# A two-layer transformer block on eight cores: the layer norm's inverse deviation per tile, with new instruction orders and a new table of PSUM banks

### What is the reference?

```python
def _layer(x, wqkv, qs, ksc, wo, lg, lb, w1, b1, w2, b2):
    q, k, v = jnp.split(shift_token(x) @ wqkv, 3, axis=-1)     # 8 heads of 64
    ...
    q, k = rotary_xpos(l2norm(q) * qs, l2norm(k) * ksc)
    o = local_attention(q, k, v)                               # windows of 128, own and previous
    x = x + o @ wo
    h = shift_token(x)
    mu = h.mean(-1, keepdims=True)
    var = h.var(-1, keepdims=True)
    h = (h - mu) / jnp.sqrt(var + 1e-05) * lg + lb
    a, g = jnp.split(h @ w1 + b1, 2, axis=-1)
    return x + (a * jax.nn.gelu(g, approximate=False)) @ w2 + b2

x = _layernorm(x + _L0_attn_ref(x, ...))
x = _layernorm(x + two_layers(x, ...))
```

### What was edited?

1. `inverse_std` works on one tile and not on a pair: one column of epsilon added and one column raised to the power, 16 times, where two columns were handled 8 times. `normed` of a tile waits for its own inverse deviation.
2. GpSimd's raising of the squared norms of q and k (`inverse_norms`, both in one operation of 16 columns) stays as it was.
3. The lists of all five engines have a new order, and the table of banks is new. Apart from `inverse_std` the calls are the same ones.

```diff
-    ... ("minus_half", 2 * H), ("eps", 2),
+    ... ("minus_half", 2 * H), ("eps", 1),
 BANK_OF = dict(
-    xT="3660701234700165",
-    q="2146206327666663",
-    k="0337344603625425",
...
-    hT="71314657",
-    wide="040476411010757243327717730153302031514216735406",
-    x="0741747074322132",
+    xT="3335167734026301",
+    q="4104240631717435",
+    k="3223123315622163",
...
+    hT="13334072",
+    wide="052127174262244147275037642025355450634101646416",
+    x="3462540262705773",
...
-        def inverse_std(f):
-            pool.wait_ge(dve_mv, f.second.done(1, 1))
-            pool.tensor_tensor(ve[:], mv[:, :, 1], eps[:], ALU.add).then_inc(pool_ve, 1)
-            pool.wait_ge(pool_ve, f.done(1, 1))
-            pool.tensor_tensor(rstd[:], ve[:], half[:, 0:2], ALU.pow).then_inc(pool_rstd, 1)
+        def inverse_std(g):
+            n = g.slot(2)
+            pool.wait_ge(dve_mv, g.done(1, 1))
+            pool.tensor_tensor(ve[:, n:n + 1], mv[:, n, 1:2], eps[:, 0:1], ALU.add).then_inc(pool_ve, 1)
+            pool.wait_ge(pool_ve, g.done(1, 1))
+            pool.tensor_tensor(rstd[:, n:n + 1], ve[:, n:n + 1], half[:, 0:1], ALU.pow).then_inc(pool_rstd, 1)
...
         def normed(g):
             n = g.slot(2)
-            dve.wait_ge(pool_rstd, g.g // 2 + 1)
+            dve.wait_ge(pool_rstd, g.done(1, 1))
```

More of the change, by code:

```diff
@@ L2032, in order_on_vector @@
     a.variance(2)
+    a.normed(1)
     t.k_cos(T(0))
     t.k_sin(T(0))
-    a.normed(1)
     t.norms(T(0), 1)
     t.norms(T(0), 0)
+    a.z_out(3)
     t.clip(T(0))
-    a.y_sum(3)
+    a.normed(2)
     a.least(4)
     t.x_low(T(1))
+    t.q_sin(T(0))
+    a.y_sum(3)
+    t.q_cos(T(0))
+    t.x_low(T(2))
     a.statistics(3)
-    t.q_sin(T(0))
-    t.q_cos(T(0))
-    a.inverse_sum(4)
-    a.normed(2)
-    a.variance(3)
-    a.v_out(1)
     t.k_cos(T(1))
     t.k_sin(T(1))
-    t.k_low(T(0))
-    t.norms(T(1), 1)
-    t.norms(T(1), 0)
-    t.q_low(T(0))
-    t.x_low(T(2))
-    t.clip(T(1))
-    a.normed(3)
+    t.q_sin(T(1))
+    a.variance(3)
+    t.norms(T(1), 0)
+    t.norms(T(1), 1)
+    a.v_out(1)
+    t.clip(T(1))
+    t.q_low(T(0))
+    t.k_low(T(0))
     a.least(5)
-    t.q_sin(T(1))
+    a.inverse_sum(4)
     t.q_cos(T(1))
@@ L2067, in order_on_vector @@
     t.least_of(T(0), 6)
-    a.z_out(4)
     t.least_of(T(0), 7)
     t.inverse_sums(T(0), 0)
+    t.weights_low("wo", 0, 0)
+    t.k_cos(T(2))
+    t.k_sin(T(2))
+    a.normed(3)
+    t.inverse_sums(T(0), 1)
+    t.k_low(T(1))
+    t.q_low(T(1))
+    t.q_sin(T(2))
+    t.q_cos(T(2))
+    a.z_out(4)
+    t.norms(T(2), 0)
     t.norms(T(2), 1)
-    t.k_cos(T(2))
+    t.least_of(T(1), 0)
+    t.clip(T(2))
+    t.least_of(T(1), 1)
+    t.least_of(T(1), 2)
     a.y_sum(4)
-    t.q_low(T(1))
-    t.k_low(T(1))
-    t.inverse_sums(T(0), 1)
-    t.k_sin(T(2))
-    t.q_sin(T(2))
-    t.least_of(T(1), 0)
-    t.least_of(T(1), 1)
-    t.q_cos(T(2))
-    t.least_of(T(1), 2)
-    t.norms(T(2), 0)
     t.x_low(T(3))
-    t.clip(T(2))
     t.least_of(T(1), 3)
+    a.statistics(4)
     t.least_of(T(1), 4)
@@ L2089, in order_on_vector @@
     t.least_of(T(1), 6)
-    a.statistics(4)
-    t.weights_low("wo", 0, 0)
+    t.o_low(T(0))
+    t.inverse_sums(T(1), 0)
     t.least_of(T(1), 7)
-    t.inverse_sums(T(1), 0)
-    a.variance(4)
-    t.o_low(T(0))
-    a.least(6)
+    t.q_low(T(2))
     t.k_cos(T(3))
     t.inverse_sums(T(1), 1)
+    t.k_sin(T(3))
     t.norms(T(3), 1)
-    t.q_low(T(2))
-    t.k_sin(T(3))
+    a.variance(4)
+    t.q_sin(T(3))
     t.norms(T(3), 0)
+    t.q_cos(T(3))
+    a.least(6)
+    a.least(7)
     t.k_low(T(2))
@@ L2123, in order_on_vector @@
-    a.inverse_sum(7)
+    a.variance(5)
     t.least_of(T(2), 7)
-    a.y_sum(5)
-    t.o_low(T(1))
-    t.k_cos(T(4))
-    a.z_out(6)
-    t.k_sin(T(4))
-    a.statistics(5)
-    t.q_low(T(3))
-    a.variance(5)
-    t.inverse_sums(T(2), 1)
-    t.k_low(T(3))
-    t.norms(T(4), 1)
-    a.normed(5)
-    t.q_sin(T(4))
-    t.norms(T(4), 0)
-    t.q_cos(T(4))
-    t.clip(T(4))
+    t.norms(T(4), 0)
+    t.q_sin(T(4))
+    t.q_cos(T(4))
+    a.normed(5)
+    a.z_out(6)
+    t.norms(T(4), 1)
+    t.inverse_sums(T(2), 1)
@@ L2141, in order_on_vector @@
+    t.q_low(T(3))
+    t.k_cos(T(4))
+    t.clip(T(4))
+    t.k_sin(T(4))
+    t.x_low(T(5))
+    t.k_low(T(3))
+    a.y_sum(6)
+    t.o_low(T(1))
+    a.z_out(7)
+    a.statistics(6)
     t.least_of(T(3), 0)
+    a.variance(6)
     t.least_of(T(3), 1)
-    a.y_sum(6)
-    a.statistics(6)
-    t.middle(T(1))
-    t.x_low(T(5))
-    a.variance(6)
     t.least_of(T(3), 2)
     t.least_of(T(3), 3)
+    a.y_sum(7)
+    t.statistics(T(0))
     t.least_of(T(3), 4)
-    a.z_out(7)
+    t.inverse_sums(T(3), 0)
@@ L2152, in order_on_vector @@
+    a.normed(6)
     t.least_of(T(3), 5)
     t.least_of(T(3), 6)
-    t.statistics(T(1))
-    t.inverse_sums(T(3), 0)
-    a.normed(6)
     t.least_of(T(3), 7)
-    a.y_sum(7)
+    t.k_cos(T(5))
+    a.statistics(7)
+    t.k_sin(T(5))
+    t.norms(T(5), 0)
+    t.norms(T(5), 1)
+    t.q_low(T(4))
+    t.middle(T(1))
+    a.variance(7)
     t.q_sin(T(5))
+    t.o_low(T(2))
     t.inverse_sums(T(3), 1)
-    t.q_low(T(4))
-    a.statistics(7)
-    t.q_cos(T(5))
-    a.variance(7)
-    t.norms(T(5), 0)
+    t.x_low(T(6))
@@ L2185, in order_on_vector @@
+    t.norms(T(6), 1)
+    t.inverse_sums(T(4), 0)
+    t.least_of(T(4), 7)
+    t.statistics(T(1))
+    t.k_cos(T(6))
+    t.norms(T(6), 0)
+    t.normed(T(0))
+    t.k_sin(T(6))
+    t.middle(T(2))
+    t.normed(T(1))
+    t.inverse_sums(T(4), 1)
+    t.q_low(T(5))
+    t.k_low(T(5))
+    t.clip(T(6))
     t.q_sin(T(6))
-    t.normed(T(0))
-    t.x_low(T(7))
     t.q_cos(T(6))
-    t.o_low(T(3))
-    t.normed(T(1))
-    t.q_low(T(5))
-    t.k_cos(T(6))
-    t.k_sin(T(6))
-    t.norms(T(6), 1)
@@ L2202, in order_on_vector @@
     t.least_of(T(5), 3)
-    t.h_low(Q(0))
-    t.least_of(T(5), 4)
-    t.least_of(T(5), 5)
-    t.statistics(T(2))
-    t.norms(T(7), 0)
-    t.inverse_sums(T(5), 0)
-    t.least_of(T(5), 6)
-    t.q_sin(T(7))
-    t.middle(T(3))
-    t.least_of(T(5), 7)
-    t.k_cos(T(7))
+    t.o_low(T(3))
+    t.w2_tail(0)
+    t.h_affine(Q(0))
+    t.least_of(T(5), 4)
+    t.q_sin(T(7))
+    t.statistics(T(2))
+    t.q_cos(T(7))
+    t.inverse_sums(T(5), 0)
+    t.least_of(T(5), 5)
+    t.h_low(Q(0))
+    t.middle(T(3))
+    t.least_of(T(5), 6)
+    t.least_of(T(5), 7)
+    t.normed(T(2))
+    t.norms(T(7), 1)
+    t.inverse_sums(T(5), 1)
+    t.k_cos(T(7))
+    t.q_low(T(6))
+    t.norms(T(7), 0)
+    t.clip(T(7))
+    t.gated(Q(0), 0)
+    t.o_low(T(4))
+    t.k_low(T(6))
     t.k_sin(T(7))
-    t.inverse_sums(T(5), 1)
-    t.q_cos(T(7))
-    t.q_low(T(6))
     t.statistics(T(3))
-    t.gated(Q(0), 0)
     t.gated(Q(0), 1)
-    t.k_low(T(6))
-    t.norms(T(7), 1)
+    t.middle(T(4))
     t.least_of(T(6), 0)
@@ L2257, in order_on_vector @@
     t.least_of(T(7), 2)
-    t.middle(T(5))
     t.least_of(T(7), 3)
-    t.x_new(T(0))
-    t.statistics(T(4))
+    t.gated(Q(1), 0)
     t.least_of(T(7), 4)
     t.least_of(T(7), 5)
+    t.x_new(T(0))
+    t.inverse_sums(T(7), 0)
     t.least_of(T(7), 6)
+    t.x_new(T(1))
+    t.least_of(T(7), 7)
     t.x_low(T(8))
-    t.least_of(T(7), 7)
-    t.inverse_sums(T(7), 0)
+    t.statistics(T(5))
+    t.gated_low(Q(1), 0)
+    t.normed(T(4))
     t.gated(Q(1), 1)
-    t.x_new(T(1))
-    t.statistics(T(5))
@@ L2301, in order_on_vector @@
-    t.least_of(T(8), 0)
     t.least_of(T(8), 1)
     t.least_of(T(8), 2)
+    t.least_of(T(8), 3)
     t.clip(T(9))
-    t.h_low(Q(2))
+    t.o_low(T(7))
+    t.statistics(T(6))
     t.k_cos(T(9))
-    t.least_of(T(8), 3)
-    t.o_low(T(7))
-    t.inverse_sums(T(8), 0)
-    t.least_of(T(8), 4)
-    t.x_new(T(2))
     t.k_sin(T(9))
     t.gated(Q(2), 0)
+    t.x_new(T(2))
+    t.least_of(T(8), 4)
     t.least_of(T(8), 5)
+    t.inverse_sums(T(8), 0)
+    t.middle(T(7))
     t.least_of(T(8), 6)
@@ L2365, in order_on_vector @@
+    t.norms(T(11), 1)
+    t.inverse_sums(T(9), 0)
+    t.norms(T(11), 0)
+    t.k_cos(T(11))
+    t.q_sin(T(11))
+    t.o_low(T(8))
+    t.x_new(T(4))
+    t.k_sin(T(11))
+    t.k_low(T(10))
+    t.q_low(T(10))
+    t.clip(T(11))
+    t.h_low(Q(3))
     t.least_of(T(10), 0)
@@ L2380, in order_on_vector @@
     t.inverse_sums(T(10), 0)
     t.least_of(T(10), 6)
-    t.gated(Q(3), 2)
+    t.statistics(T(8))
     t.least_of(T(10), 7)
-    t.q_low(T(11))
-    t.gated_low(Q(3), 1)
-    t.middle(T(8))
-    t.x_low(T(13))
-    t.norms(T(12), 1)
-    t.k_cos(T(12))
-    t.gated_low(Q(3), 2)
-    t.k_low(T(11))
-    t.k_sin(T(12))
-    t.gated(Q(3), 3)
+    t.k_cos(T(12))
+    t.norms(T(12), 1)
+    t.gated_low(Q(3), 2)
+    t.k_sin(T(12))
+    t.x_low(T(13))
+    t.k_low(T(11))
+    t.norms(T(12), 0)
+    t.clip(T(12))
@@ L2421, in order_on_vector @@
+    t.normed(T(9))
+    t.x_new(T(6))
+    t.q_low(T(12))
+    t.norms(T(13), 0)
+    t.x_low(T(14))
     t.k_low(T(12))
-    t.q_low(T(12))
-    t.statistics(T(9))
+    t.h_affine(Q(4))
+    t.clip(T(13))
```

(291 more changed lines are left out.)

1607 lines of the change are left out of this document (753 added, 854 removed).

### What does the profiler show before the change?

How to read it: one execution, slowest core, us unless ns; L and a number is a source line. 1 busy time by engine, 2 the same in 40 slices (tenths; PEclk the granted TensorE clock), 3 DMA queues, 4 the chain that set the end, 5 groups by cost and what they waited for, 6 DMA issues and landing times.

```text
span 347.7 us, 8263 instructions; the slowest of 8 cores (344.7 to 347.7 us)
## 1 busy us (share of the span) xinstructions
PE 332.1 (95%) x2788; PEld 293.5 (84%) x2788; DVE 272.2 (78%) x771; ACT 278.2 (80%) x662; POOL 249.7 (72%) x238
## 2 busy tenths in 40 slices
PE   8999989999999999899999999999999999999792
PEld 8658868978787988789899899888898899999792
DVE  0489989969989877867779977887858987586674
ACT  2475589989688999886999999999999899953440
POOL 2489879979999989695494777678988778611122
PEclk9999999999999999999999999999999999999999
DMA  6940601250133131010112001032422110000011
GB/s 161 293 148 1 146 2 33 68 146 10 30 101 90 41 91 41 1 41 0 39 62 71 3 0 32 9 92 57 120 68 63 40 39 1 10 10 23 17 47 46
DMA packets 12813, 19.91 MB, mean 57 GB/s; under 512 B 2290, under 2 KB 7524, under 8 KB 12644
## 3 DMA queue, kind: packets, MB, share of 16 engines
q1 hardware_dynamic: 12772, 19.39, 20.2%
HBM read 13.09 MB, written 1.05 MB: 41 GB/s over the span
## 4 chain that ended last, share of the span: by engine, by line
PE 64%; ACT 12%; DVE 9%; DMA 7%; issue 4%; SPq 2%; DVEq 1%; POOL 0%; POOLq 0%; ACTq 0%
PE p_pair L156 8%; PE p_pair L157 7%; PE p_pair L158 7%; ACT prob L882 4%; PE p_turn L156 4%; PE p_turn L157 3%; PE p_turn L158 3%; PE p_pair L1220 2%; DMA columns<-in_par 2%; PE p_mixed L156 2%; PE p_turn L1220 2%; DMA wqkv_as_it_came<-in_w_all 2%; PE p_mixed L157 2%; PE p_mixed L158 2%; PE p_values L156 2%
## 5 line engine op out<-in xcount | busy, mean ns | idle before, releaser
L882 ACT ACTIVATE prob<-prob,least 128x256 f32<-128x256 f32 (+1 forms) x128 | 62.2, 488 | 4.7 <-DVE least L1035 4.2
L759 POOL TENSOR_TENSOR inv_norm<-norm_clipped,minus_half 128x16 f32<-128x16 f32 x16 | 47.9, 2992 | 10.1 <-DVE norm_clipped L1012 9.9
L1035 DVE CUSTOM_DVE_ANT_0 prob<-p_pair,mask,inv_norm 128x256 f32<-128x256 f32 (+1 forms) x68 | 30.5, 460 | 7.1 <-PE p_mixed L1201 1.9
L793 POOL TENSOR_TENSOR mixed<-prob 128x256 f32<-128x256 f32 x28 | 21.2, 758 | 15.2 <-DVE rinv_second L1042 9.2
L1101 DVE TENSOR_TENSOR gT_l<-gated,gT_h 128x256 fp32r<-128x256 f32 (+1 forms) x48 | 28.0, 596 | 3.2 <-ACT gT_h L943 2.9
L943 ACT ACTIVATE gT_h<-gated 128x256 fp32r<-128x256 f32 (+1 forms) x48 | 19.7, 415 | 12.5 <-DVE gated L1094 6.4
L156 PE MATMUL p_pair<-hT_h,w_h 128*128 128x256 f32 (+1 forms) x100 | 29.2, 292 | 0.0
L158 PE MATMUL p_pair<-hT_h,w_l 128*128 128x256 f32 (+1 forms) x100 | 28.2, 282 | 0.0
L157 PE MATMUL p_pair<-hT_l,w_h 128*128 128x256 f32 (+1 forms) x100 | 28.2, 282 | 0.0
L764 POOL TENSOR_TENSOR q_rot<-q_rot,q_sin 128x512 f32<-128x512 f32 x16 | 20.7, 1292 | 8.9 <-DVE q_rot L987 8.8
L882 ACT ACTIVATION_READ_ACCUMULATOR prob<-prob,least 128x1 f32 x128 | 24.4, 191 | 0.0
(11 more groups left out here) (383 smaller groups left out, 1431.3 us busy)
## 6 DMA issues: line engine op xcount, KB each, us to landing
v_prev_first<-v_own_first SPq DMA_DIRECT2D x32, 128.0 KB, 2.4
wqkv_as_it_came<-in_w_all SPq DMA_DIRECT2D x6, 512.0 KB, 5.2
w_as_it_came<-in_w_all SPq DMA_DIRECT2D x4, 704.0 KB, 6.0
w_as_it_came<-in_w_all SPq DMA_DIRECT2D x2, 640.0 KB, 4.3
x_rows<-in_x SPq DMA_DIRECT2D x4, 256.0 KB, 6.1
rope_tab<-in_tab_base SPq DMA_DIRECT2D x1, 1024.0 KB, 8.6
wo_as_it_came<-in_w_all SPq DMA_DIRECT2D x2, 512.0 KB, 8.3
rope_tab<-in_tab_base SPq DMA_DIRECT2D x2, 512.0 KB, 4.1
```

Source lines behind the costliest of these rows:

```text
L759: pool.tensor_tensor(r[:, t.slot(2)], rt[:], half[:], ALU.pow).then_inc(pool_r, 1)
L793: pool.tensor_tensor(mixed[:, heads], prob[:, heads, P - own:P - own + D], prob[:, heads, own + D:own + P], ALU.add).then_inc(pool_mix, 1)
L882: act.activation(prob[:, h, cols], prob[:, h, cols], ACT.Exp, bias=least[:, h:h + 1], scale=-1.0, accum_out=rsum[:, h:h + 1]).then_inc(act ...
L1035: dve.tensor_tensor_reduce(prob[:, h, cols], bank(("even", "odd")[h % 2], 2 * a.g + h // 4)[:, c0 + cols.start:c0 + cols.stop], mask[:, a. ...
```

### How long did it take before?

| what | us |
|---|---|
| median of 3 runs (lowest, highest) | 349.44 (348.89, 349.76) |
| the profiled execution's own time | 349.51 |
| its span on the slowest core (range over the cores) | 347.7 (344.7 to 347.7) |
| TensorE matmuls busy | 332.1 (95%) |
| ScalarE busy | 278.2 (80%) |
| VectorE busy | 272.2 (78%) |
| GpSimd busy | 249.7 (72%) |
| TensorE's share of the chain that ended last | 64% |

### What was expected?

The prediction took TensorE to bound the kernel: 349.4 us less about 1.4 from the order and the saved wait, plus 0.5 for GpSimd, given as 348.6 us, range 345.6 to 351.9.

### Faster or slower?

New time over old: 1.0053, so slower.

The changed kernel took 351.43 us (median of 7 runs, 350.12 to 352.49) against 349.44 us before (median of 7, 348.75 to 350.36): ratio 1.0053, 95% interval 1.0027 to 1.0078. It is slower by about 2 us, where 348.6 us and a small gain were forecast.

The account below looks back on a forecast made before the run.

Parts of the forecast that it names:

- TensorE bounds; about 9 us of gaps can be won back; the products are the same.: TensorE, whole kernel: busy 332.07 of 347.70 us, 15.6 idle, 6.3 of them tail; about 9 us recoverable by a new order.
- GpSimd gets 4.7 us more, of which 0.5 us show.: GpSimd's inverse deviation: sixteen single tiles 11.9 us against 7.2 for eight pairs; mostly in idle time, 0.5 us added.
- The new order and the saved wait gain 1.4 us, so 348.6 us.: All lists and VectorE's wait for the inverse deviation: order and wait together save about 1.4 us from 349.4.
- The tail of TensorE's list turns Q(6) early and gives cover; around Q(7) nothing differs.: End of TensorE's list: Q(6) ahead of T(14)'s output and T(15)'s values covers its normalisation chain; no separate size.
- Slower if GpSimd comes late with k's rows or the probabilities, or if banks and orders open gaps in TensorE: 351.8 us.: Strongest way to slower: fuller GpSimd late, new TensorE gaps, two or three more of 1 us; chance of slower 0.28.

### Why was the prediction wrong?

The forecast was 348.6 us, a gain of 0.8 us; the kernel took 351.43, 2.0 us more than before (ratio 1.0053, 1.0027 to 1.0078). The main cause is one transfer issued late. In SyncE's new list the copy that brings V's rows to the other half of the partitions for T(1) stands behind the shift of T(0)'s rows and behind the 704 KB of the second half of w1. It left at 69.3 us where it had left at 52.2 and took 6.2 us to land where it had taken 2.3. TensorE came to the values of T(1) before that, and stood idle for 0.9 to 3.2 us on the eight cores; on two of the four with the longest waits it then ran for some 3 us at a granted clock of 0.5, 1.2 GHz for 2.4. In SyncE's lists, before and after:

```
before                              after
load_weights("w1", 0, 0)            copy_v(T(0))
copy_v(T(0))                        load_weights("w1", 0, 0)
load_shared()                       shift_rows(T(0))
copy_v(T(1))                        load_weights("w1", 0, 1)
first_row(T(1))                     copy_v(T(1))
refill_tables(0)                    first_row(T(1))
shift_rows(T(0))                    copy_v(T(2))
load_weights("w1", 0, 1)            ...
copy_v(T(2))
```

With that one call moved ahead again the wait was gone, the clock stayed at 1.00 and the mean span of the cores at full clock fell from 346.8 to 344.5 us (58 spans; 346.0 for the kernel before); the one whole time of that kernel is 349.37 us. With the same call moved back in the otherwise unchanged kernel before, TensorE waited 7.7 us and the mean span rose by 9.7 us, to 355.7.

- **"TensorE bounds; about 9 us of gaps can be won back; the products are the same."** Right, and it was the right lens: the matmuls stayed 2788, busy 330.9 us for 332.1, and TensorE was idle 18.7 us for 15.6.
- **"GpSimd gets 4.7 us more, of which 0.5 us show."** Right in the busy time (4.8 us by the durations); the 0.5 us are too small for 20 spans to tell from nothing. The per-tile operations measured 0.192 + 0.560 us, 12.0 us in all for 7.2. Put into the kernel before with its old orders, they raised GpSimd's busy time from 250.0 to 254.2 us on the same core and the mean span from 346.0 to 346.5 us.
- **"The new order and the saved wait gain 1.4 us, so 348.6 us."** The term failed as it stood, since the late copy is part of the new order; the rest of it was of the right sign. With the copy of T(1) early, the new kernel's mean span is 1.5 us under that of the kernel before, GpSimd's part included, where the sum had a net gain of about 0.9 (its terms add up to 348.5 us). New orders and new banks are in this together. They are worth it only with the operation per tile: with the early copy and pairs put back, the first tile's normalisation moved down to the second's, the mean span is 348.0 us, 3.4 us above the same kernel with tiles. The granted clock makes more than half of that (an estimate): TensorE's gaps near 140 and 160 us were 1.8 us for 1.5 and 1.6, and behind one or both the clock fell to 0.5 for some 3 us on all four profiled cores with pairs and on none with tiles.
- **"The tail of TensorE's list turns Q(6) early and gives cover; around Q(7) nothing differs."** The wait for the low part of h stayed at 1.5 us for 1.6 before, at Q(7), as said. Whether the earlier transpose of Q(6) gave anything was not measured.
- **"Slower if GpSimd comes late with k's rows or the probabilities, or if banks and orders open gaps in TensorE: 351.8 us."** The time is nearly that, the mechanism is not, so this nearness is luck. The gap was opened by SyncE, an engine of which the prediction read no row. This is the step that failed: of the five new lists only the end of TensorE's was weighed, and the sum took the order as one term drawn from TensorE's gaps. The full diff of SyncE's list showed `copy_v(T(1))` falling from a place ahead of the shift of T(0)'s rows to one behind `load_weights("w1", 0, 1)`, and the trace before had all that was needed: the same copy issued at 52.2 us, the w1 half at 68.5, the values of T(1) at 67.8 us, and, for the copy of T(2) right behind that w1 half, 5.5 us from issue to landing for 2.3 of the copy of T(1).

Why the loss in the metric (2.0 us) is larger than in the mean core (0.8 us): the metric is the slowest core, and the wait is unequal. In each neighbouring pair one core got its 704 KB later, 6.5 to 7.7 us after issue for 5.3 to 5.9: core 0 had the w1 half landing 7.7 us after issue and waited 3.2 us, core 1 had 5.6 and 1.0. Over all executions the slower core of a pair had a mean span of 348.4 us and the faster 345.2; before it was 346.6 and 345.4; with the copy early 345.6 and 343.5. Why neighbours get it unequally is not shown. The Trainium skill, "HBM Reference", section "Specifications (TRN2)", says that the two NeuronCores of a domain share its bandwidth; no run here loads one core alone, so none tests whether that is the reason.

That the copy came after the w1 half and not beside it agrees with the Trainium skill, "DMA: Bandwidth & Descriptors", section "Queues, rings and completion order": descriptors are consumed in ring order on each DMA engine, and a transfer's semaphore increment lands only after earlier writes of that engine. By the trace of core 6 the 704 KB landed at 75.3 us and TensorE's wait for the copy ended at 76.4; the copy's two transfers took 6.2 us (median), where the median over the kernel is 2.4.

Open: why the two gaps near 140 and 160 us are longer with pairs, and how the kernel with the early copy stands against the kernel before in the metric, of which there is one execution at full clock (349.37 us against a median of 349.8). The 1.5 us by which the new orders with the early copy are ahead can in part be the clock as well: in the old orders it fell behind a gap of 1.6 us near 140 us on two of eight profiled cores of the kernel before and on three of four with the operation per tile. The new table of banks was not tried alone.

### What carries over to other kernels?

When a change brings new lists for all engines, read the queue that issues the transfers first: for each small transfer that a product needs, look for the large prefetch and the waits that now stand ahead of it, and compare its issue time in the old trace with the time at which its reader comes. A prefetch with tens of microseconds of slack should be issued behind such copies; here the w1 half was issued at 68 us and TensorE first read w1 at 129 us, though ScalarE, which rounds it, waited 1.1 us for it. In this kernel 5 us of added work on an engine busy 72% of the time were a lesser risk than one late copy of two times 128 KB: the first cost about 0.5 us, not clear of nothing, the second 2.3 us of the mean core. And where gaps of TensorE look alike, compare the granted clock behind them: gaps of 1.8 us for 1.5 and 1.6 came with a fall of the clock that cost more, by the estimate above, than the added length of the gaps.

### What did the runs show of the hardware?

- A wait can cost more than its length: four transposes took 1.12 us for 0.60 after TensorE had stood without a matmul from 73.7 to 76.4 us, with the granted clock at 0.50 in the stretch behind. It fell on cores 2 and 6 (waits of 2.3 and 2.8 us) and not on cores 0 and 4 (3.2 and 2.3 us), so it is not the length of the wait alone that decides; the executions of one kernel spread (core spans of 343.3 to 350.6 us in the changed kernel, 344.5 to 349.0 before). Two gaps of 1.8 us, some 18 to 20 us apart, were enough to bring the clock down behind one of them or both on eight of eight cores; gaps of 1.55 and 1.6 us at the same two places did so on none of eighteen.
- Neighbouring cores do not get the same 704 KB in the same time: it landed after 5.6 us on core 1 and after 7.7 us on core 0, issued at 67.4 and 67.5 us, each counted from its own core's start.
- A copy of two times 128 KB issued right behind those 704 KB landed after 5.5 to 6.2 us, one with nothing large ahead of it after 2.3 us.
- GpSimd's power of one column took 0.560 us and of two columns 0.702, so two operations of one column take 0.42 us more than one of two.
